# Latent attention: an order of its own for each engine, and PSUM banks given out by due release

**Trace summary.** One profiled execution on the slowest core, in us unless ns is written; L12 is line 12 of the kernel. 1 busy time (PEld: TensorE's weight loads), 2 busy tenths in 40 slices (PEclk: granted clock), 3 DMA queues, 4 the chain that ended last, 5 costly groups with the idle time before them and its releaser, 6 DMA issues. The chain is left out here.

```text
span 2768.5 us, 45326 instructions
## 1 busy us (share of the span) xinstructions
PE 2555.4 (92%) x17264; PEld 1706.4 (62%) x17264; DVE 1777.0 (64%) x3208; ACT 1494.4 (54%) x2039; POOL 1653.5 (60%) x1471
## 2 busy tenths in 40 slices
PE   5799999999999999999995799999999999989996
PEld 3577777777777777777774455545554555445543
DVE  4678677777778777777741575646564675556661
ACT  3257776677765777666762344443444453443443
POOL 2477666666666666676651155664467465754575
PEclk8799999999999999999997799999999999999998
DMA  7110010010111100000000100000000000000000
GB/s 260 48 34 29 12 31 28 28 37 22 39 37 48 37 14 26 28 30 29 17 15 21 65 1 24 8 1 31 17 15 1 12 20 31 1 1 24 24 1 8
DMA packets 68434, 79.93 MB, mean 29 GB/s; under 512 B 11048, under 2 KB 52348, under 8 KB 67196
## 3 DMA queue, kind: packets, MB, share of 16 engines
q1 hardware_dynamic: 68220, 77.03, 8.8%
HBM read 56.04 MB, written 20.97 MB: 28 GB/s over the span
## 5 line engine op out<-in xcount | busy, mean ns | idle before, releaser
L1629 ACT ACTIVATE g_pt<-ps 128x1024 f32<-128x1024 f32 x288 | 293.7, 1020 | 481.3 <-PE ps L1499 481.3
L1833 POOL TENSOR_TENSOR g_total<-g_total,g_pt 128x1024 f32<-128x1024 f32 x168 | 399.9, 2381 | 140.0 <-ACT g_pt L1629 134.7
L1737 DVE TENSOR_REDUCE g_most<-ps 128x2 f32<-128x1024 f32 (+3 forms) x256 | 261.7, 1025 | 99.8 <-PE ps L1468 95.4
L1513 PE MATMUL ps<-g_pt,g_latV 128*64 128x512 f32 x1152 | 310.3, 617 | 0.0
L1830 POOL TENSOR_TENSOR g_total<-g_pt 128x1024 f32<-128x1024 f32 x56 | 133.5, 2384 | 289.7 <-ACT g_pt L1629 262.4
L1468 PEld LDWEIGHTS ps<-g_lat_hi,g_q_hi 64*128 64x128 f32 x768 | 73.3, 184 | 228.8 <-issue 80.5
L1468 PE MATMUL ps<-g_lat_hi,g_q_hi 64*128 64x512 f32 (+3 forms) x768 | 165.9, 425 | 43.4 <-DVE g_q_lo L1717 19.1
L1213 POOL TENSOR_TENSOR l_act_lo<-l_u,l_act_hi 114x512 fp32r<-114x512 f32 x96 | 124.1, 1293 | 127.1 <-ACT l_act_hi L941 127.0
L1041 DVE CUSTOM_DVE_ANT_0 ps<-ps,l_mask 128x256 f32<-128x256 f32 (+1 forms) x512 | 190.5, 440 | 12.7 <-PE ps L677 11.9
L1733 DVE TENSOR_TENSOR ps<-ps,g_mask 128x256 f32<-128x256 f32 x256 | 109.0, 426 | 118.7 <-PE ps L1468 118.7
L1099 DVE SCALAR_TENSOR_TENSOR l_u<-ps,l_b,l_u 114x512 f32<-114x512 f32 x96 | 70.6, 749 | 171.2 <-ACT l_u L931 139.1
(11 more groups left out here) (241 smaller groups left out, 7257.9 us busy)
## 6 DMA issues: line engine op xcount, KB each, us to landing
l_tab<-turns SPq DMA_DIRECT2D x64, 128.0 KB, 2.2
f_xtok<-in_L_attn_x_bld_dram SPq DMA_DIRECT2D x4, 1024.0 KB, 13.5
xnorm<-f_xT SPq DMA_DIRECT2D x4, 1024.0 KB, 5.3
l_xw<-xnorm SPq DMA_DIRECT2D x8, 512.0 KB, 4.3
mid<-l_xw SPq DMA_DIRECT2D x8, 512.0 KB, 3.3
l_xw<-mid SPq DMA_DIRECT2D x8, 512.0 KB, 4.3
state<-l_xw SPq DMA_DIRECT2D x8, 512.0 KB, 3.1
g_xn<-xnorm SPq DMA_DIRECT2D x8, 512.0 KB, 4.3
```

The source lines that it names most:

```text
L1513: last = pe.matmul(ps[64 * a:64 * a + 64, BPV, :], latV[:, units[u][0] % 2, k, :], PT[:, i % NPT, a, :], start=(i == first[u]), stop=(i == ...
L1629: act.activation(PT[:, i % NPT, :, :], ps[:, BST:BST + 2, :], ACT.Exp).then_inc(s["ex"], 1)
L1737: dve.tensor_reduce(to, ps[:, bank:bank + 2, 0:n], AX_X, ALU.max, negate=True).then_inc(s["mx"], 1)
L1833: pool.tensor_tensor(to, to, here, ALU.add).then_inc(s["sum"], 1)
```

**Starting point.**

| what | number |
|---|---|
| median of 3 runs | 2777.76 us (2777.74 to 2779.83) |
| the profiled execution's own time | 2770.4 us |
| its span | 2768.5 us |
| TensorE matmul busy over the span | 2555.4 us (92%) |
| VectorE, ScalarE, GpSimd busy over the span | 64%, 54%, 60% |
| mean granted clock of TensorE | 0.973 of full |
| stage with the change | about 1540 us to the end |

**Reference program.**

```python
def _L0_attn_ref(x_bld, Wq, Wkv_down, Wk_up, Wv_up, Wout):
    q_blhd = jnp.einsum('bld,dhk->blhk', x_bld, Wq)
    latent_bll = jnp.einsum('bld,dc->blc', x_bld, Wkv_down)
    k_blhd = jnp.einsum('blc,chk->blhk', latent_bll, Wk_up)
    v_blhd = jnp.einsum('blc,chk->blhk', latent_bll, Wv_up)
    attn = jnp.einsum('bqhd,bkhd->bhqk', q_blhd, k_blhd) / jnp.sqrt(jnp.asarray(HD, dtype=x_bld.dtype))
    ...
    attn = jax.nn.softmax(jnp.where(mask, attn, neg_inf), axis=-1)
    y_blhd = jnp.einsum('bhqk,bkhd->bqhd', attn, v_blhd)
    return jnp.einsum('bqhd,hdo->bqo', y_blhd, Wout)
...
xn = _layernorm(x, axis=-1)
s = _L0_attn_ref(xn, ...)
g = _silu(_L0_ffn_ref(xn, ...))
x = x + s * g
```

**Change tried.** Each engine's list is now sorted for itself. An event's due time is an anchor, counted in steps, plus an offset from a table `DUE` by engine, kind of work and a variant of it (parity of a step or chunk, number of the query, whether the unit's keys span one or two score tiles). On TensorE weigh i now stands 3.5 to 3.8 steps behind step i in due time, where it was two slots behind before; `evacuate` is an event of its own on ScalarE. `place` walks TensorE's list and gives each event one bank, or a pair, whose readers are due to be done first; TensorE waits for the readers of whatever held those banks before. `split_x` waits for the latent of the chunk before, and TensorE's `query` for the low part of the input; matmuls and all other operations, their number and their shapes are as they were.

```diff
--- before.py
+++ after.py
@@ -1244,81 +1244,105 @@
 class Plan:
 
 
+    DUE = {
+        "pe": {"latent": (-6.58, -3.49), "values": (5.23, 13.65),
+               "query": (-0.46, -3.75, -10.23, -3.8, -6.06, -2.02, -3.49, -3.31), "shift": (-2.37, -0.43),
+               "scores": (-2.61, -1.76), "step": (-3.09, -2.92), "weigh": (0.72, 0.62), "total": (3.62, 2.54),
+               "wout": (10.11, 6.99), "back": (29.54, 10.74)},
+        "act": {"split_x": (-1.55, -2.84), "latent": (-4.08, -0.86), "values": (7.82, 16.92),
+               "query": (1.53, -1.23, -2.18, -1.8, -4.26, -0.33, -2.08, -0.94), "step": (-0.84, -0.64),
+               "evacuate": (2.47, 3.13), "total": (5.37, 5.06), "divide": (8.88, 7.46), "gate": (-3.88, 9.27)},
+        "dve": {"latent": (-4.03, 1.67), "query": (1.29, -1.4, -2.09, -2.05, -3.65, 0.38, -1.44, -1.2),
+               "shift": (-0.15, 2), "scores": (-0.17, 0.53), "scale": (6.26, 6.79), "wout": (12.99, 9.19),
+               "back": (33.69, 13.44)},
+        "pool": {"split_x": (5.81, 2.48), "step": (7.34, 7.45), "divide": (15.86, 15.5)},
+    }
+    BANKS = {"latent": (1, "dve", "latent"), "values": (1, "act", "values"), "query": (2, "dve", "query"),
+             "shift": (1, "dve", "shift"), "scores": (2, "dve", "scores"), "step": (2, "act", "step"),
+             "weigh": (1, "act", "evacuate"), "total": (1, "dve", "scale"), "wout": (2, "dve", "wout"),
+             "back": (2, "dve", "back")}
+    LEAD = {"split_x": (1,), "latent": (2,), "values": (2,), "query": (3, 4, 7, 7)}
...
-        Z = B * NC
-        slots = {}
-        put = lambda i, *event: slots.setdefault(i, []).append(event)
-        chunk_of = lambda u: u // W
-        gone = lambda z: self.final[W * z + W - 1] + 7
-
-        def scores(u):
-            t = self.units[u][1]
-            return [("scores", u, jp, kb) for jp in range(4) for kb in range(t // TC + 1)]
-
...
-        for u, (b, t, g) in enumerate(self.units):
-            z, i0 = chunk_of(u), self.first[u]
-            n = self.final[u] - i0 + 1
-            if u + 1 < U:
-                put(i0, "shift", u + 1)
-            if z + 1 < Z:
-                if u % W == 1:
-                    put(i0, "split_x", z + 1)
-                if u % W == 2:
-                    put(i0, "latent", z + 1)
-                    put(self.final[u], "values", z + 1)
-                if u % W in (3, 4):
-                    put(i0, "query", z + 1, u % W - 3)
-                if u % W == W - 1:
-                    put(i0, "query", z + 1, 2)
-                    put(i0, "query", z + 1, 3)
-            if u + 2 < U:
-                items = scores(u + 2)
-                for m, item in enumerate(items):
-                    put(i0 + m * n // len(items), *item)
-            put(self.final[u] + 4, "total", u)
-            put(self.final[u] + 5, "scale", u)
-            ready = self.final[u] + 6
-            if z:
-                ready = max(ready, gone(z - 1) + 1)
-            put(ready, "divide", u)
-        for z in range(Z):
-            put(gone(z) - 4, "gate", z)
-            put(gone(z), "wout", z)
-            put(gone(z) + 1, "back", z)
-        end = max(slots) + 1
-        rank = {"total": 2, "wout": 3, "back": 3}
-        self.order = []
-        for i in range(-1, end):
-            now = sorted(slots.get(i, []), key=lambda e: rank.get(e[0], 0))
-            if 0 <= i < len(self.steps):
-                self.order.append(("step", i))
-            if 0 <= i - 2 < len(self.steps):
-                self.order.append(("weigh", i - 2))
-            self.order += now
-
-        self.ring = [e for e in self.order if e[0] in ("latent", "values", "query", "scores", "shift", "wout", "back")]
-        self.bank = {e: 2 * (r % 2) for r, e in enumerate(self.ring)}
-        self.n_scores = {e: r for r, e in enumerate(e for e in self.ring if e[0] == "scores")}
+        U, Z = len(self.units), B * NC
+        self.score_list = [("scores", u, jp, kb) for u in range(U) for jp in range(4) for kb in range(self.tail(u) + 1)]
+        self.n_scores = {e: n for n, e in enumerate(self.score_list)}
+        one = lambda kind, n: [(kind, i) for i in range(n)]
+        self.all = {"scores": self.score_list, "query": [("query", z, h) for z in range(Z) for h in range(4)]}
+        for kind in ("split_x", "latent", "values", "gate", "wout", "back"):
+            self.all[kind] = one(kind, Z)
+        for kind in ("shift", "evacuate", "total", "scale", "divide"):
+            self.all[kind] = one(kind, U)
+        for kind in ("step", "weigh"):
+            self.all[kind] = one(kind, len(self.steps))
+        self.program = {engine: sorted((e for kind in self.DUE[engine] for e in self.all[kind]),
+                                       key=lambda e: self.due(engine, e)) for engine in self.DUE}
+        self.place()
 
     def tail(self, u):
         return self.units[u][1] // TC
+    def start(self, u):
+        return self.first[u] if u >= 0 else 4 * u
+    def anchor(self, event):
+        kind, n = event[:2]
+        W = 2 * TC
+        if kind in ("step", "weigh"):
+            return n
+        if kind == "scores":
+            at = event[2] * (self.tail(n) + 1) + event[3]
+            return self.start(n - 2) + at * (self.start(n - 1) - self.start(n - 2)) / (4 * (self.tail(n) + 1))
+        if kind == "shift":
+            return self.start(n - 1)
+        if kind in self.LEAD:
+            return self.start(W * (n - 1) + self.LEAD[kind][event[2] if len(event) > 2 else 0])
+        return self.final[W * n + W - 1 if kind in ("gate", "wout", "back") else n]
+    def part(self, event):
+        kind, n = event[:2]
+        if kind in ("step", "weigh"):
+            return n % 2
+        if kind == "query":
+            return 4 * (n % NC) + event[2]
+        return self.tail(n) if kind in ("shift", "scores", "evacuate", "total", "scale", "divide") else n % NC
+    def due(self, engine, event):
+        return self.anchor(event) + self.DUE[engine][event[0]][self.part(event)]
+    def place(self):
+        free, last = [-99.0] * 8, [None] * 8
+        self.bank, self.before = {}, {}
+        for e in self.program["pe"]:
+            kind, n = e[:2]
+            if kind == "weigh" and n != self.first[self.steps[n][0]]:
+                self.bank[e], self.before[e] = self.bank["weigh", self.first[self.steps[n][0]]], []
+                continue
+            wide, engine, reader = self.BANKS[kind]
+            now = self.due("pe", e)
+            until = self.due(engine, (reader, self.steps[n][0]) if kind == "weigh" else (reader,) + e[1:])
+            if wide == 2:
+                at = min(range(0, 8, 2), key=lambda i: (max(free[i], free[i + 1]), i))
+            else:
+                at = min(range(8), key=lambda i: (max(free[i], now), -free[i ^ 1], i))
+            self.bank[e] = at
+            self.before[e] = list(dict.fromkeys(last[i] for i in range(at, at + wide) if last[i]))
+            for i in range(at, at + wide):
+                free[i], last[i] = until, e
 
...
-    BST, BPV, BL = 4, 6, 7
...
-                "shift": lambda u: ("r", u + 1), "wout": lambda z: ("prod", KD * (z + 1)),
-                "back": lambda z: ("y", 2 * (z + 1))}
-        free = {e: done[plan.ring[r - 2][0]](*plan.ring[r - 2][1:]) for r, e in enumerate(plan.ring) if r >= 2}
+                "shift": lambda u: ("r", u + 1), "step": lambda i: ("ex", i + 1),
+                "weigh": lambda i: ("ev", steps[i][0] + 1), "total": lambda u: ("ctx", u + 1),
+                "wout": lambda z: ("prod", KD * (z + 1)), "back": lambda z: ("y", 2 * (z + 1))}
...
-                def step(i):
+                def step(i, bank):
 
                     u, k = steps[i]
                     b, t, g = units[u]
-                    if i:
-                        pe.wait_ge(s["ex"], i)
                     if i == 0:
                         pe.wait_ge(s["selr"], 1)
                     if i == first[u]:
                         pe.wait_ge(s["r"], u + 1)
                     tok, keys = slice(t % TC * P, (t % TC + 1) * P), slice(k * P, (k + 1) * P)
...
-                def weigh(i):
+                def weigh(i, bank):
 
                     u, k = steps[i]
                     if i == first[u]:
                         pe.wait_ge(s["sel"], u + 1)
-                        if u:
-                            pe.wait_ge(s["ev"], u)
                         pe.wait_ge(s["v"], u // W + 1)
                     else:
                         pe.wait_ge(s["ex"], i + 1)
                     for a in range(2):
-                        last = pe.matmul(ps[64 * a:64 * a + 64, BPV, :], latV[:, units[u][0] % 2, k, :],
+                        last = pe.matmul(ps[64 * a:64 * a + 64, bank, :], latV[:, units[u][0] % 2, k, :],
                                          PT[:, i % NPT, a, :], start=(i == first[u]), stop=(i == final[u]),
                                          skip_group_check=True)
                     last.then_inc(s["pv"], 1)
...
```

(91 more changed lines are left out.)

**Effect.** Run time went down by 3.7%.

The kernel takes 2675.69 us after the change (2670.91 to 2678.03, 4 runs) against 2777.75 us in the same comparison, a ratio of 0.963 with a 95% interval of 0.9614 to 0.9647.

The account below looks back on a forecast made before the run. TensorE bounds the last stage: 68.5 us idle, less 19 at the end and about 31 of floor, leaves 18, plus 5 makes 23; waits say 38. Taking 30 between them, 2777.8 - 30 = 2748 us, range 2728 to 2774.

Parts of the forecast that it names:

- TensorE bounds the stage and only its idle time can come back: From 1650 us to the end TensorE is busy 1049.5 of 1118 us; the change can return only its 68.5 us idle.
- the densest stretch shows a floor of 2.9 us of idle time in 100: From 2350 to 2450 us TensorE idles 2.9 us, mostly at shape changes; at that rate the stage keeps about 31 us.
- nothing but idle time could come back: In the last stage no matmul is taken away, so only TensorE's idle time, 68.5 us, can be returned.
- the stage's first 100 us add perhaps 5 us: The same idle account for the stage's first 100 us adds perhaps 5 us, making 23 us from evening out.
- the four largest waits, 38 us, are the upper mark: Four groups of TensorE waits for VectorE, 18.2 + 7.6 + 7.2 + 5.1 = 38 us, from the two-pair ring; most should go.
- weigh further behind its step helps: With weigh four places behind its step instead of two, a step no longer waits for the exponential just before it.
- the end of the kernel gives nothing: The last 38 us hold 19 us idle in a chain that keeps its operations and dependences; no gain counted.
- The way to the slow side: Fixed lists make TensorE stand for banks with late readers: 36 us more, 2814 us; chance 0.13 of slower by over 0.2%.

**Why the kernel became 102 us faster, and where the forecast of 30 us failed.**

The main cause: TensorE, which bounds the stage, no longer stands for a PSUM bank whose reader isn't done, and hardly for late data. Held against the median interval between starts of each kind of matmul, its late starts fell from 89 to 14 us, of 96 us that the stage became shorter in the traces. Fewer changes of tile shape (688 for 777) gave about 16 us, and 5 us less were lost to half the granted clock. (From the first instruction of the kernel to the last the traces show 92 of the 102 us, as the profiled execution before took 2770.4 us, 7 us less than the median.)

The banks and the orders do it together: with the new orders and the old fixed banks the kernel took 2760.8 us, with the one old list and all eight banks given out by a timing of TensorE's list 2743.7 us, with both changed 2675.7 us, from 2777.8 us.

**That TensorE bounds the stage and only its idle time can come back** was right in its first half. Matmuls and shapes are the same; no other engine took over (GpSimd, the next, is 78% busy in the stretch from 2290 to 2390 us, while TensorE is at 99.2%).

**That the densest stretch shows a floor of 2.9 us of idle time in 100** was the first step that failed. I called those gaps changes of shape without looking at one. In the timeline the matmuls of weigh and scores follow with no gap; the gaps are waits (two of them, for the low part of a query, make 2.0 of the 2.9 us). After the change, 1690 to 1790 us is busy for 100.00 of 100 us, against 97.52 before. The floor took about 31 us out of the sum. Visible idle time in the stage fell from 79 to 27 us, and 19 of the 27 are at the very end.

**That nothing but idle time could come back** was the second failed step, worth 40 us. Busy time of TensorE in the stage fell from 1143.8 to 1104.1 us. About 17 us of this are waits that the profile hides: matmuls start 0.23 us apart and are drawn 0.39 us long, so each wait hides up to 0.16 us in busy time. The Trainium skill (Perfetto Trace Analysis, Tensor Engine Instruction) says that TensorE's end times are computed by the profiler and not observed; the drawn bars that outlast the next start agree with that. About 16 us more are changes of shape that are gone, whose longer intervals count as busy too, and most of the rest is time at half the clock.

**That the stage's first 100 us add perhaps 5 us** was a term of the sum, and much too small. From the stage's first matmul to its 25th step, some 120 us, the kernel took 119.3 us against 145.2: 26 us less. The first step came 20.9 us after the first matmul and not 32.1, and TensorE spent 8 us of this stretch at half the granted clock against 25 before. By an estimate the clock made at most 9 us of the 26, as 17 to 18 us fewer ran at half speed; the rest is order and banks. From the 25th step to the last the kernel is 72 us faster.

**That the four largest waits, 38 us, are the upper mark** followed from the same two errors; they did vanish. The list of waits holds only what is left uncovered. Nor were all four waits for banks alone: with the old list and well-placed banks, scores still stood 6.5 us for the low part of a query, which is their data.

**That weigh further behind its step helps** (the forecast said four places; in the sorted list it is three) was right in direction and wrong in kind. With weigh two steps behind, all else of the change kept, the kernel took 2771.0 us, but TensorE waited 25.4 us there for reductions of scores with steps that don't read them. It was the banks' spacing that the place of weigh kept apart: about 1 us of other work between the scores and the next step. The move also made 139 more changes of shape, about 28 of the 95 us; 68 us are late starts. That this one offset is worth 95 us says how finely the placement is balanced, not that lag is worth 95 us.

**That the end of the kernel gives nothing** was right: 19 us idle in the last 36 us against 19 in the last 38.

**The way to the slow side** (TensorE standing for banks whose readers are late, 36 us more) did not come about at these offsets, though the mechanism is real: it is what took most of the gain away with weigh two steps behind.

How the 102 us split over the parts of the change is clear only in part. Choosing banks well within the old list is worth 2777.8 - 2743.7 = 34 us; its late starts fell from 89 to 49 us. The remaining 68 us need the new orders. With the banks left as they were, the orders gave 17 us, which agrees with their fewer changes of shape (about 18 us in that trace), and no fewer late starts (93 us). With three pairs of banks shared, the new orders had 59 us of late starts, with all eight 14 us. So the orders shorten the list of TensorE by themselves and shorten its waits only together with the banks. The Trainium skill (TensorEngine Tiling (Array Packing), Key Properties) states that a change of tiling mode drains TensorE; the intervals here agree, 322 for 233 ns into the shape of weigh, 523 for 473 out of it and 334 for 233 behind it. With the sums moved next to weigh in the kernel before, there were 107 fewer changes of shape and yet no gain (2780.7 us), as late starts grew by 28 us. Whether each engine needs an order of its own, or one better common list would do, was not tried: a common list needs its banks and offsets fitted anew.

**What to carry to other kernels.**

When an engine reads as 92 to 97% busy, ask first whether the rest is a floor: look at the gaps in the timeline, and take the time between starts, since bars that overlap hide waits in busy time. Compare each interval with others of its kind: a first matmul that is longer on average than its neighbours is no sign of a wait where another shape stands in front of it. Count the changes of shape before and after a reordering (89 fewer were about 16 us here). PSUM banks are then best given out by how long ago they were written against how long their reader takes, for all purposes together. Pooling alone was not settled: with three shared pairs on the old list the kernel took 2781.6 us, but it lost 24 us to the half clock while its late starts fell by 17 us. So look at the granted clock of the stage before calling two variants the same. The Trainium skill (Perfetto Trace Analysis, Matmuls) advises to rotate independent groups through banks so that the evacuation overlaps the next matmuls; the runs agree, and add that the spacing in time decides (2780.5 and 2743.7 us for two placements of all eight banks on one list), and that moving one kind of work by a step undoes it unless the banks are placed anew.

**What I had not expected of the hardware.**

TensorE can be busy for 100.00 of 100 us over 631 matmuls of three shapes with the granted clock at 1.00, so the changes of shape show up in the start intervals alone. The cost of weigh's shape is spread over three intervals (322 for 233 ns in, 523 for 473 out, 334 for 233 after), none of which is a gap in the profile. The start of the stage is where the granted clock differs between variants that have the same matmuls: 0.92 before and 0.59 with three shared pairs on the old list in the 62 us from 1556 us on, with 331 matmuls done and 203.
